# Fewer constant products, projections split into high and low parts from chunk 3 on, and two weights loaded by ScalarE

## The edit

The constant products, 33 in eight places, become two batches of seven. The loads of Wk and Wr are issued by ScalarE instead of SyncE. From chunk 3 on, k, v and r are made from a high and a low part of the weights and of the normed input, in three fp32r matmuls. The last norm's variance plus epsilon is made by VectorE instead of GpSimd. The orders of steps on all four engines change throughout.

```diff
+    SPLIT = 3
...
+        xn_hi, xn_lo = sb("xn_hi", [P, R, N], F32R), sb("xn_lo", [P, R, N], F32R)
+        mix_hi, mix_lo = sb("mix_hi", [P, 3, P], F32R), sb("mix_lo", [P, 3, P], F32R)
...
         @block.sync
-            for n, w in enumerate((Wk, Wv, Wr, Wo)):
+            for n, w in ((1, Wv), (3, Wo)):
                 sp.dma_start(mix_w[:, n, :], w).then_inc(ld_mix_w, 16)
...
         @block.gpsimd
+            def rstd3_last():
+                c = NC - 1
+                pool.wait_ge(out_set, c + 1 - R)
+                pool.wait_ge(var3_last_set, 1)
+                pool.tensor_tensor(rstd[:, 3, c % R, 0], var_eps[:, 3, c % R, 0], neg_half[:, 0], ALU.pow).then_inc(ln_rstd[3], 1)
...
-            variance3(7); rstd3(7)
+            negate_mean3(5); shift3(5); variance3(6); rstd3(6); negate_mean3(6); shift3(6); rstd3_last()
...
         @block.scalar
+            for n, w in ((0, Wk), (2, Wr)):
+                nc.scalar.dma_start(mix_w[:, n, :], w).then_inc(ld_mix_w, 16)
             nc.scalar.preload_act_table(ACT.Gelu)
...
+            def high_mix():
+                act.wait_ge(mix_wT_set, 1)
+                nc.scalar.copy(mix_hi[:, :, :], mix_wT[:, 0:3, :]).then_inc(mix_hi_set, 1)
+
+            def high_xn(c):
+                act.wait_ge(xnT_set, c)
+                wait(act, v_made, c + 1 - R)
+                wait(act, r_made, c + 1 - R)
+                nc.scalar.copy(xn_hi[:, c % R, :], xnT[:, c % R, :]).then_inc(xn_hi_set, 1)
...
-            mix_weights(); k_copy(0); att_weights(); r_gate(0); rout_weights(); value_out_weights(); xn_rows(1)
+            mix_weights(); high_mix(); k_copy(0); att_weights(); r_gate(0); value_out_weights(); rout_weights()
...
         @block.tensor
+            def project_split(dst, n, c):
+                nc.tensor.matmul(dst, mix_hi[:, n, :], xn_hi[:, c % R, :], start=True, stop=False)
+                nc.tensor.matmul(dst, mix_hi[:, n, :], xn_lo[:, c % R, :], start=False, stop=False)
+                return nc.tensor.matmul(dst, mix_lo[:, n, :], xn_hi[:, c % R, :], start=False, stop=True)
+
+            def split_k(c):
+                pe.wait_ge(mix_lo_set, 1)
+                pe.wait_ge(xn_lo_set, c + 1 - SPLIT)
+                pe.wait_ge(u_set, c)
+                project_split(KR[:, 0:N], 0, c).then_inc(k_made, 1)
...
-            begin_busy(10); turn_mix_weights(); turn_xn(0); keep_busy(2); make_k(0); make_v(0); turn_att_weights()
-            make_r(0); turn_rout_weights(); fold_value_out(); keep_busy(5); make_mix(0); fold_att_bias()
-            keep_busy(7); turn_xn(1); keep_busy(1); turn_hn(0); make_k(1); make_v(1); make_qo(0); make_kv(0)
-            keep_busy(1); make_score(0); make_r(1); turn_xn(2); make_att(0); keep_busy(5); make_v(2); keep_busy(2)
-            make_mix(1); turn_hn2(0); make_k(2); make_logits(0); make_r(2); up(0); up(1); turn_xn(3); up(2); up(3)
+            begin_busy(7); turn_mix_weights(); turn_xn(0); make_k(0); make_v(0)
+            turn_att_weights(); make_r(0); turn_rout_weights(); fold_value_out(); make_mix(0)
+            fold_att_bias(); turn_xn(1); make_k(1); turn_hn(0); make_v(1); make_r(1)
+            make_qo(0); make_kv(0); make_score(0); make_att(0); turn_xn(2); keep_busy(7)
+            make_v(2); turn_hn2(0); make_mix(1); make_logits(0); up(0); make_k(2); up(1); make_r(2); up(2); down(0)
...
         @block.vector
+            def low_mix():
+                dve.wait_ge(mix_hi_set, 1)
+                dve.tensor_tensor(mix_lo[:, :, :], mix_wT[:, 0:3, :], mix_hi[:, :, :].bitcast(F32), ALU.subtract).then_inc(mix_lo_set, 1)
+
+            def low_xn(c):
+                dve.wait_ge(xn_hi_set, c + 1 - SPLIT)
+                wait(dve, v_made, c + 1 - R)
+                wait(dve, r_made, c + 1 - R)
+                dve.tensor_tensor(xn_lo[:, c % R, :], xnT[:, c % R, :], xn_hi[:, c % R, :].bitcast(F32),
+                                  ALU.subtract).then_inc(xn_lo_set, 1)
...
+            def variance3_last():
+                dve.wait_ge(ln_moments[3], NC + 1)
+                dve.wait_ge(ln_rstd[3], NC - R)
+                variance(NC - 1, 3, 1.0, EPS).then_inc(var3_last_set, 1)
...
-            first_constants(); stats0(0); moments0(0); variance0_first(); sigmoid_negate(); xn_first()
-            sigmoid_end(); xnT_first(); decay_begin(); decay_double(1); decay_double(2); stats0(1); kv_product(0)
+            first_constants(); stats0(0); moments0(0); variance0_first(); sigmoid_negate(); xn_first(); stats0(1)
+            xnT_first(); sigmoid_end(); decay_begin(); decay_double(1); kv_product(0); decay_double(2)
```

More of the change, by code:

```diff
@@ L165, in build @@
         hn2_turned_first = sem("hn2_turned_first")
-        last_set = sem("last_set")
+        mix_hi_set, mix_lo_set, xn_hi_set, xn_lo_set = (
+            sem(n) for n in ("mix_hi_set", "mix_lo_set", "xn_hi_set", "xn_lo_set"))
+        last_set, var3_last_set = sem("last_set"), sem("var3_last_set")
         last_y = [sem(f"last_y{b}") for b in range(B)]
@@ L314, in variance3 @@
             def variance3(c):
-                pool.wait_ge(ln_moments[3], c + 1 + c // (NC - 1))
+                assert c < NC - 1
+                pool.wait_ge(ln_moments[3], c + 1)
                 wait(pool, ln_rstd[3], c + 1 - R)
@@ L393, in _ @@
[L393 to L406, removed]
-            variance3(7); rstd3(7)
+            variance0(1); negate_mean0(1); rstd0(1); shift0(1); negate_mean1(0); rstd1_first(); rstd1_second()
@@ new lines, in _ @@
+            shift1(0); negate_mean0(2); variance0(2); rstd0(2); shift0(2); variance0(3); xb_rows(0); wkv_ins(1)
+            negate_mean0(3); rstd0(3); res_rows(0); rstd2(0); shift0(3); variance1(1); rstd1(1); negate_mean1(1)
+            shift1(1); xb_rows(1); wkv_ins(2); res_rows(1); variance2(1); negate_mean2(1); rstd2(1); shift2(1)
+            variance1(2); rstd1(2); negate_mean1(2); shift1(2); wkv_ins(3); variance0(4); negate_mean0(4); rstd0(4)
+            shift0(4); xb_rows(2); variance0(5); negate_mean0(5); res_rows(2); variance2(2); negate_mean2(2)
@@ new lines, in _ @@
+            rstd2(2); variance1(3); shift2(2); rstd1(3); negate_mean1(3); shift1(3); rstd0(5); shift0(5)
+            variance0(6); negate_mean0(6); rstd0(6); shift0(6); variance3(0); rstd3(0); xb_rows(3); negate_mean3(0)
+            shift3(0); wkv_ins(4); variance0(7); negate_mean0(7); rstd0(7); shift0(7); res_rows(3); variance2(3)
+            negate_mean2(3); rstd2(3); shift2(3); variance1(4); rstd1(4); negate_mean1(4); shift1(4); variance3(1)
+            rstd3(1); negate_mean3(1); shift3(1); xb_rows(4); wkv_ins(5); res_rows(4); variance2(4); negate_mean2(4)
@@ new lines, in _ @@
+            rstd2(4); shift2(4); variance1(5); rstd1(5); negate_mean1(5); shift1(5); variance3(2); rstd3(2)
+            negate_mean3(2); shift3(2); xb_rows(5); wkv_ins(6); res_rows(5); variance2(5); negate_mean2(5); rstd2(5)
+            shift2(5); variance1(6); rstd1(6); negate_mean1(6); shift1(6); variance3(3); rstd3(3); negate_mean3(3)
+            shift3(3); xb_rows(6); wkv_ins(7); res_rows(6); variance2(6); negate_mean2(6); rstd2(6); shift2(6)
+            variance1(7); rstd1(7); negate_mean1(7); shift1(7); variance3(4); rstd3(4); negate_mean3(4); shift3(4)
@@ L409, in _ @@
+            xb_rows(7); res_rows(7); variance2(7); negate_mean2(7); rstd2(7); shift2(7); variance3(5); rstd3(5)
+            negate_mean3(5); shift3(5); variance3(6); rstd3(6); negate_mean3(6); shift3(6); rstd3_last()
         @block.scalar
         def _(act):
+            for n, w in ((0, Wk), (2, Wr)):
+                nc.scalar.dma_start(mix_w[:, n, :], w).then_inc(ld_mix_w, 16)
             nc.scalar.preload_act_table(ACT.Gelu)
@@ L565, in _ @@
[L565 to L569, removed]
@@ L585, in _ @@
-            out_rows(6); gelu(60); gelu(61); gelu(62); gelu(63); store_last()
+            mix_weights(); high_mix(); k_copy(0); att_weights(); r_gate(0); value_out_weights(); rout_weights()
+            xn_rows(1); xnT_cols(1); k_copy(1); hnT_cols(0); xp_rows(0); q_copy(0); high_w1(0); r_gate(1)
+            score_tanh(0); xn_rows(2); high_w1(1); high_w1(2); high_w1(3); xnT_cols(2); xn_rows(3); high_x_first()
+            logits_copy(0); route_tanh(0); route_best(0); soft_den(0); k_copy(2); gelu(0); gelu(1); r_gate(2)
@@ new lines, in _ @@
+            hn_rows(1); xp_rows(1); hnT_cols(1); gelu(2); gelu(3); q_copy(1); xnT_cols(3); gelu(4); gelu(5)
+            score_tanh(1); high_xn(3); gelu(6); gelu(7); hn2_rows(1); k_copy(3); hn2T_cols(1); high_x(1); hn_rows(2)
+            logits_copy(1); xp_rows(2); hnT_cols(2); route_tanh(1); soft_den(1); gelu(8); route_best(1); r_gate(3)
+            gelu(9); xn_rows(4); q_copy(2); gelu(10); gelu(11); score_tanh(2); gelu(12); gelu(13); gelu(14)
+            hn2_rows(2); gelu(15); hn_rows(3); hn2T_cols(2); high_x(2); hnT_cols(3); logits_copy(2); xp_rows(3)
@@ new lines, in _ @@
+            xnT_cols(4); route_tanh(2); high_xn(4); soft_den(2); route_best(2); gelu(16); gelu(17); xn_rows(5)
```

(126 more changed lines are left out.)

44 lines of the change are left out of this document (removed).

## The computation

```python
xn = layernorm(x, ln_gamma, ln_beta)
k, v, r = xn @ Wk.T, xn @ Wv.T, xn @ Wr.T
kv = k * v
shifted = exclusive_cumsum(kv * sigmoid(time_decay) ** t)
wkv = sigmoid(time_first) * kv + sigmoid(time_decay) * shifted
x = layernorm(x + (sigmoid(r) * wkv) @ Wo.T)
x1 = x + attention(layernorm(x, ln1_w, ln1_b))      # causal over the two rows of the batch
hn2 = layernorm(x1, ln2_w, ln2_b)
gates = top2_of(softmax(hn2 @ router_w.T))
y = sum_e((gelu(hn2 @ w1[e]) * gates[:, e]) @ w2[e])  # 8 experts, all computed
out = layernorm(x1 + y)
```

## The kernel as it stood

| | before |
|---|---|
| median of 3 runs | 161.97 us (161.65 to 162.08) |
| profiled execution, its own time | 162.35 us |
| its span in the profile | 160.6 us |
| TensorE busy in the span | 152.4 us (95%) |
| TensorE busy from 26 to 140 us | 114.0 of 114 us |
| VectorE, ScalarE, GpSimd busy | 113.5, 98.5, 64.8 us |
| constant products: records, busy | 66, 11.1 us |
| chain of waits: share of TensorE | 87% |

### Profiler output for the unedited kernel

How to read it: one execution, slowest core, us unless ns; L and a number is a source line. 1 busy time by engine, 2 the same in 40 slices (tenths; PEclk the granted TensorE clock), 3 DMA queues, 4 the chain that set the end, 5 groups by cost and what they waited for, 6 DMA issues and landing times.

```text
span 160.6 us, 4030 instructions
## 1 busy us (share of the span) xinstructions
PE 152.4 (95%) x1233; PEld 147.8 (92%) x1233; DVE 113.5 (71%) x486; ACT 98.5 (61%) x247; POOL 64.8 (40%) x163
## 2 busy tenths in 40 slices
PE   7988999999999999999999999999999999999970
PEld 7967678999999999999999999999999999999970
DVE  2589689789879848974799469845897486566451
ACT  3133875955883998558947793779365945842420
POOL 7307854406818781426060705451425407003002
PEclk9999999999999999999999999999999999999999
DMA  3439910000000000000010001010000010100101
GB/s 83 125 80 327 288 36 0 0 0 8 0 2 4 0 0 14 25 0 0 2 37 0 2 6 33 0 37 0 0 0 6 2 33 4 33 0 0 39 0 33
DMA packets 8453, 5.05 MB, mean 31 GB/s; under 512 B 1640, under 2 KB 7920, under 8 KB 8432
## 3 DMA queue, kind: packets, MB, share of 16 engines
q1 hardware_dynamic: 8224, 4.73, 10.5%
q10 hardware_dynamic: 144, 0.07, 0.1%
q0 software_dynamic: 64, 0.00, 0.0%
HBM read 3.74 MB, written 1.05 MB: 30 GB/s over the span
## 4 chain that ended last, share of the span: by engine, by line
PE 87%; DVE 5%; POOL 3%; issue 2%; POOLq 1%; DVEq 0%
PE D L762 35%; PE Z L748 8%; PE Z L750 8%; PE Z L749 8%; PE KR L593 7%; PE AT L593 5%; PE QK L593 3%; PE D L597 3%; PE TV L593 2%; PE Z L739 1%; PE Z L740 1%; PE Z L743 1%; PE AT L590 1%; POOL rstd L259 1%; DVE csum L914 1%
## 5 line engine op out<-in xcount | busy, mean ns | idle before, releaser
L762 PE MATMUL D<-w_sb,hid 128*128 128x128 f32 x504 | 66.1, 276 | 0.0
L762 PEld LDWEIGHTS D<-w_sb,hid 128*128 128x128 f32 x504 | 61.6, 191 | 0.3
L553 ACT ACTIVATE hid<-Z 128x512 f32<-128x512 f32 x64 | 37.9, 594 | 32.2 <-PE D L762 25.0
L1078 DVE SCALAR_TENSOR_TENSOR res<-D,gates,res 128x128 f32<-128x128 f32 x126 | 38.3, 345 | 20.7 <-PE D L762 19.3
L748 PE MATMUL Z<-x_hi,w_hi 128*128 128x256 f32 x112 | 36.7, 328 | 0.0
L750 PE MATMUL Z<-x_hi,w_lo 128*128 128x256 f32 x112 | 31.5, 281 | 0.0
L749 PE MATMUL Z<-x_lo,w_hi 128*128 128x256 f32 x112 | 31.5, 281 | 0.0
L259 POOL TENSOR_TENSOR rstd<-var_eps,neg_half 128x2 f32<-128x2 f32 (+1 forms) x32 | 25.0, 781 | 3.6 <-POOL var_eps L293 1.6
L293 POOL TENSOR_SCALAR var_eps<-moments 128x2 f32<-128x2 f32 x36 | 7.1, 198 | 37.5 <-DVE moments L816 26.6
L749 PEld LDWEIGHTS Z<-x_lo,w_hi 128*128 128x128 f32 x112 | 21.3, 190 | 0.2
L748 PEld LDWEIGHTS Z<-x_hi,w_hi 128*128 128x128 f32 x112 | 21.2, 189 | 0.3
(11 more groups left out here) (132 smaller groups left out, 260.5 us busy)
## 6 DMA issues: line engine op xcount, KB each, us to landing
x_rows<-in_L_attn_x SPq DMA_DIRECT2D x8, 128.0 KB, 3.0
w_sb<-in_L_ffn_w SPq DMA_DIRECT2D x1, 1024.0 KB, 6.4
out<-res SPq DMA_DIRECT2D x7, 128.0 KB, 1.8
att_w<-in_L_ffn_in_proj_w SPq DMA_DIRECT2D x1, 192.0 KB
mix_w<-in_L_attn_Wk SPq DMA_DIRECT2D x1, 64.0 KB, 2.2
mix_w<-in_L_attn_Wv SPq DMA_DIRECT2D x1, 64.0 KB, 2.3
mix_w<-in_L_attn_Wr SPq DMA_DIRECT2D x1, 64.0 KB, 2.2
mix_w<-in_L_attn_Wo SPq DMA_DIRECT2D x1, 64.0 KB, 2.2
```

The lines of the kernel that those rows point to most:

```text
L553: nc.scalar.activation(hid[:, k % HG, :, :].rearrange("p t n -> p (t n)"), Z[k % 2][:, :], ACT.Gelu).then_inc(hid_set, 1)
L762: last = nc.tensor.matmul(D[k % 2][:, b * P:(b + 1) * P], hid[:, k % HG, t, b * P:(b + 1) * P], w2_sb[:, e, t, :], start=(t == 0), stop=(t ...
L1078: last = dve.scalar_tensor_tensor(out=res[:, c, b, :], in0=D[k % 2][:, b * P:(b + 1) * P], scalar=gates[:, c, b, e:e + 1], in1=res[:, c, b ...
```

## Measured

New time over old: 1.020, so slower.

| | before | after |
|---|---|---|
| median | 161.94 us (161.65 to 162.08) | 165.04 us (164.82 to 165.60) |
| ratio of after to before | | 1.020, interval 1.0178 to 1.0221 |
| profiled execution, its own time | 162.35 us | 164.96 us |
| its span | 160.6 us | 163.0 us |
| its mean granted clock of TensorE | 1.00 | 0.964 |

The change makes the kernel 3.1 us slower; the two profiled executions are 2.6 us apart. The last three lines place the loss: the stretch from the first expert matmul to the last product is as long as before, and it begins 2.35 us later. Whatever was lost was lost before 28.4 us. The mean granted clock by itself does not tell the time: the other three executions of the changed kernel, 165.11, 164.82 and 165.60 us, have it at 0.965, 0.992 and 1.000.

The account below looks back on a forecast made before the run. It took TensorE as busy without a gap from 26 to 140 us, so every matmul there counts in full. 161.97 - 1.05 - 0.5 = 160.4, put at 160.6 us for new waits; range 158.9 to 162.4.

Parts of the forecast that it names:

- the later constant products filled waits: Start, after the first batch: removing these constant products alone shortens nothing, counted as 0.
- strongest counter-case: Start: fewer constant products drop TensorE to the slow pace, doubling short products before 24 us; costs about 2.5 us, 162.9; slower 0.20.
- the two gains of the sum: 1.05 us from split projections in the dense stretch and 0.5 us from an earlier xnT at the start.
- the dense stretch did not begin slow: Dense stretch from 26 us: the strongest counter-case had it begin slow, within its cost of about 2.5 us.
- The split projections: Dense stretch, k, v, r of chunks 3 to 7: three split products take 0.36 us against 0.43, saving 1.05 us over 15.
- The copies on ScalarE and VectorE: Dense stretch: five extra copies and five subtractions fit into idle time of these engines, nothing added.
- The start: Seven front products and two ScalarE loads pull xnT forward 0.9 us; chunk 1 statistics give back about 0.4; counted 0.5 us.
- The epsilon on VectorE: Last norm at the end: moving the epsilon to VectorE was counted as 0.

## Review

### Why the prediction was wrong

**The main cause: the clock.** The forecast was 160.6 us and the kernel took 165.04, because with 14 constant products instead of 33 the granted clock of TensorE fell to half (1.2 GHz) from just before 8 to 11 us and from 14.6 to 21.4 us. With the constant products alone put back into the changed kernel, 165.04 us became 161.89 (the kernel before: 161.83 beside it) and the clock 1.00. With the constant products of the kernel before reduced to the same two batches and nothing else changed, it took 164.39. From the normed rows of chunk 1 to the score product TensorE's part of the chain of waits took 5.77 us at the half rate and 3.32 at the full one, with the same steps in the same order, and the dense stretch began 2.67 us later than with the products back.

The step of the prediction that failed is its statement that the later constant products filled waits, so that their removal shortens nothing; its sum put this at 0. It may be true of the time that they hold the engine, and it asks the wrong question: what they did was to keep the clock up for the short matmuls between them. Measured, taking constant products out cost 2.56 us in the old order (161.83 to 164.39) and 3.15 in the new one (161.89 to 165.04). With the later ones put back and the first batch left at seven the kernel took 162.84 us at the median, so by the medians the later ones alone were worth 2.20 us of the 3.15. The forecast had this mechanism as its strongest counter-case, with short products before 24 us at twice their time and 162.9 us in all, and gave slower a chance of 0.2. Its rows showed the price (the same product at 0.23 and at 0.13 us a record), and the start was a chain through TensorE. So the mechanism was known to it as a rival, with a weight much too small and a size of 2.5 us near the 2.6 to 3.2 measured. The rest of the miss is that of the two gains of the sum the one at the start did not come, and the other was used up by the new order. One detail of it was wrong: the dense stretch did not begin slow, as the clock was back at 1.00 from 21.5 us on, before the second batch of seven constant products, which starts at 23.94.

The Trainium skill ("TensorE: Matmul & The Clock Gate", section "What's actually happening") says that the clock is gated between two rates by how busy the array has been of late. The trace agrees: in windows of half a microsecond the granted clock is 0.50 or 1.00, with values in between only where it changes.

**The split projections: right, 1.05 us forecast.** With the orders of the changed kernel and the constant products back, plain projections took 163.01 us (1.00 above the kernel before beside it) and split ones 161.89 (0.06 above it); the stretch of expert matmuls was 129.70 us long with plain and 128.64 with split ones, 1.06 us apart. A split v held TensorE for 0.35 us, a plain one for 0.43. The copies on ScalarE and VectorE that the split needs cost nothing that can be seen there.

**Where that gain went: into the new order.** With the constant products back the changed kernel is as fast as before, not 1 us faster. In the old order k and r of chunk 2 (0.43 us each) ran before the first expert matmul, k in a wait of the start and r just ahead of that matmul; in the new one they stand behind it, inside the stretch where every matmul counts. That puts 0.86 us into this stretch, and the start has not become shorter by as much: its end moved only from 26.05 to 25.73 us, about what r had held there (25.70 to 26.05). The rest of the stretch, 128.64 against 128.57 us, is 1.06 us saved, 0.86 us moved in, and some 0.3 us in small waits (by difference).

As far as the traces and the program show, this follows from the order of VectorE's list. With the constant products back the timeline has:

```profile
19.16 0.73 POOL L383 TENSOR_TENSOR wkv_in<-kv,decay_tab 128x256 f32<-128x256 f32 x1
...
22.20 0.86 DVE L970 TENSOR_TENSOR_SCAN csum<-ones,csum,wkv_in 128x128 f32<-128x128 f32 x2
...
25.57 0.41 DVE L993 TENSOR_TENSOR u_rows<-KR,x_rows 128x256 f32<-128x256 f32 x1
...
26.54 0.59 PE L617 MATMUL KR<-xnT,mix_wT 128*128 128x256 f32 x2
```

where the kernel before had

```profile
19.53 0.73 POOL L371 TENSOR_TENSOR wkv_in<-kv,decay_tab 128x256 f32<-128x256 f32 x1
...
20.29 0.86 DVE L914 TENSOR_TENSOR_SCAN csum<-ones,csum,wkv_in 128x128 f32<-128x128 f32 x2 [0.26 <-POOL wkv_in L371]
...
24.01 0.42 DVE L937 TENSOR_TENSOR u_rows<-KR,x_rows 128x256 f32<-128x256 f32 x1
...
24.57 0.67 PE L593 MATMUL KR<-xnT,mix_wT 128*128 128x256 f32 x2
```

The input of the scan of chunk 1 (wkv_in) is ready 0.4 us earlier than before, at 19.89 us. But the new list has the scan behind the end of the attention of chunk 0 and its statistics, where the old one has it ahead of them, so it starts 1.9 us later. From the scan the time mixing of chunk 1 follows, and its sum with x (u_rows) comes 1.6 us later. The program lets k of a chunk start only when u_rows of the chunk ahead of it is there, as both pass through the same tile KR. With u_rows of chunk 1 done at 25.98, k of chunk 2, and r behind it, could not run before the first expert matmul at 25.73. No run moved the scan by itself, so this is argued and not shown.

**The start: 0.5 us forecast, none came.** Fewer products at the front were to bring xnT forward by up to 0.9 us, less 0.4. It (the turned normed rows of chunk 0, which k, v and r need) came 0.35 us earlier, at 6.73 instead of 7.08. The two loads by ScalarE, issued beside the load of x, made x arrive later, so that its statistics began at 3.53 us instead of 2.89; with all four loads on SyncE they began at 2.94. But without the loads by ScalarE xnT was no earlier, at 6.87: the weights were turned from 5.06 on instead of 4.74, and the statistics of chunk 1, ahead of xnT on VectorE, waited 1.04 us for their load. The half rate from just before 8 us on then took the 0.35 us back: the mixed rows of chunk 0 came later than before (they start at 11.95 us, before at 11.60). With the later constant products back and still seven at the front, the profiled execution kept the clock at 1.00 there, and nearly the same xnT, at 6.70, led to the mixed rows at 11.31. That execution had the first expert matmul 0.4 us earlier than with ten at the front, but seven of ten executions took 162.65 to 163.25 us, and the median of 162.84 is above the 161.89 with ten products at the front, so a safe gain was not found there either. Loading from SyncE did not help the whole (165.18 us), as the clock fell all the same.

**The epsilon on VectorE: 0 forecast, about 0.1 measured.** From where the chain of waits leaves TensorE for VectorE to the last output step it is 3.11 us after (157.20 to 160.31) and 3.19 before (154.79 to 157.98).

### What to carry to other kernels

Idle-looking matmuls in a start can be load-bearing: before they are removed, ask what the granted clock does without them, and price every TensorE step on the chain at the half rate. When a stretch is bound by one engine, moving work into it from a stretch with waits costs its full time, even if the step itself got cheaper: k and r of chunk 2 took back 0.86 of 1.06 us. And the kernels whose start ran at the half rate scattered by 0.78 to 1.55 us over four runs each, against 0.65 over ten with all the constant products back, so test a gain of 1 us at a clock that holds.

### What was not expected of the hardware

The first fall of the clock came although TensorE had not stood still for long: it was busy for half of the time from 4 to 8 us, and its longest wait there was 0.84 us. Ahead of the second fall, at about 14.6 us, it had been idle since about 13.4. Two loads of 64 KB from a second engine, issued at 0.80 and 1.27 us, delayed the 128 KB load that SyncE issued at 0.80 by 0.6 us.

And the recorded clock cannot be taken at its word in the first microseconds. In the changed kernel the window from 2 to 4 us reads 1.00, but the batch of 14 records there took 3.35 us, and the same batch at 23.94 us, also at 1.00, took 1.73. In the kernel before, the four records that turn the weights at 5.47 us took 1.06 us at a recorded 1.00; in the changed kernel, at 4.74, they took 0.63. With only the constant products of the kernel before reduced to two batches, the products at 8.37 us still took as long as at 0.50, and the record there reads 1.00. So the recorded falls of the changed kernel are borne out by the durations, and a recorded 1.00 ahead of the first fall need not be.
